# One table of sums in place of two tables of rows: scatters that add, and a shorter last stage

## The chip, the cores and the metric

The kernel runs on one NeuronCore of one Trainium2 chip. The metric is the device time of one execution in microseconds; three runs of the kernel before gave 1683.63, 1688.87 and 1695.46 us, median 1688.87. The profile is of a fourth execution, which took 1691.46 us.

In the rows, PE is TensorE, DVE is VectorE, ACT is ScalarE, POOL is GpSimd and SP is SyncE. A q behind a name (SPq, POOLq) is that engine's sequencer, which also issues DMAs.

## The reference

One transformer layer with adaptive modulation on x of shape (4, 1024, 256), all float32: 4096 tokens of 256 numbers. An attention half with 16 heads gives a new x. Then comes a mixture of 16 experts, which is the half that the change touches:

```python
logits = xf @ router_w.T + router_b
top_w, top_e = jax.lax.top_k(jax.nn.softmax(logits, axis=-1), 2)
top_w = top_w / jnp.sum(top_w, axis=-1, keepdims=True)
...                                # for each expert:
h = jax.nn.silu(xf @ W1.T) * (xf @ W3.T)
y = h @ W2.T
yn = (y - mu) / jnp.sqrt(var + LN_EPS) * gm + bt
acc = acc + coeff[:, None] * yn    # coeff: the token's weight for this expert, or 0
...
x = x + gb * out                   # gb: one row of 256 per batch
```

So each token is served by two experts, and its two weighted rows are added, multiplied by the batch's gate `gb` and added to the x after attention.

## The kernel before, in words

The program has three stages with a barrier of all engines behind each; each engine's instructions are written out by hand in order, and semaphores are the only links between engines.

**Attention and routing** (to about 1078 us). A table `SCHEDULE` of steps says which side work each engine puts between which of the 512 softmax steps. SP's part of it issues the loads of x, the copies that stack queries and keys, and the stores. The routing chooses two experts for each token, with a position in that expert's list. `send_rows` (POOL) then sends each token's row twice into a table `xs` in HBM, sorted by expert: k is 0 for the first and 1 for the second choice. Column `DEST` of the row that is sent holds the row number in the table of results `zs` where this result is to go, and column `WEIGHT` its weight. `iota` writes `DEST`, so that the second choice goes to the second half of `zs`: `base=(k * B + g) * T`. `zs` therefore has 2 x 4096 rows, and P = 128 spare rows for tiles that are not full.

**Experts** (about 1078 to 1649 us). 80 tiles of 128 sorted rows, in a loop unrolled by RING = 8. For each tile SP loads the rows (`xt`) and, where a tile begins a new expert, its weights; PE transposes and multiplies; ACT copies and applies SiLU; DVE multiplies and normalizes two tiles at a time into one of 4 buffers `yb`. POOL has the last part of each tile (lines 1398 to 1414): it waits for `y_normed` (from DVE), multiplies by `gm` (L1401), drains, adds `bt` (L1403), drains, multiplies by the weight (L1405), copies the destinations into `dest` (L1406), drains and raises `tile_done`, which lets SP load a tile 8 further on. It then waits for `y_stored` of the scatter before, raises `y_free` (L1411), which gives DVE a buffer back, and issues the scatter of the tile's 128 rows of 1 KB into `zs` (L1412). After the last scatter it waits until that has landed, and the barrier follows.

**The end** (about 1649 us to 1689.7 us). SP loads the first half of `zs` (`za`), ACT the second half (`zb`), 4 loads of 1 MB each. DVE makes three passes over 128 x 2048 numbers for each of the 4 batches: `za + zb` (L1453), times the gate (L1455), plus `res`, the x after attention (L1457). SP stores each batch when its third pass is done.

Of the kernel before, what the change touches and what calls it, by code (L numbers as in the profile page):

```python
# [5 lines left out]
ALU = mybir.AluOpType  # L6
# [7 lines left out]
P = 128  # L14
# [24 lines left out]
def adaln_kernel(nc, x, wq_t, wk_t, wv_t, wo_t, router_t, router_b, w1_t, w2_t, w3_t, ln_g, ln_b, c_t, wmod, out):  # L39
# [198 lines left out]
    XW = D + 16  # L238
    DEST = D
    WEIGHT = D + 1  # L240
    SPARE_ROW = 2 * B * T
    xs = nc.dram_tensor("xs", (E * CAP + P, XW), F32).ap()
    zs = nc.dram_tensor("zs", (2 * B * T + P, D), F32).ap()

    with ExitStack() as top:
        def tensor(ctx, name, shape, dt=F32):
# [36 lines left out]
        c_in = sem("c_in")  # L283
        zeros_set = sem("zeros_set")
        idle_stored = sem("idle_stored")
        silu_given = sem("silu_given")
        mods_ready = sem("mods_ready")
        mods_stored = sem("mods_stored")
# [50 lines left out]
        def send_rows(pool, g):  # L339

            pool.wait_ge(pos_ready, g + 1)
            for k in range(2):
                if g or k:
                    pool.wait_ge(sorted_out, 16 * NT * (2 * g + k))
                pool.iota(Hrows[:, :, DEST].bitcast(I32), [[1, NT]], base=(k * B + g) * T, channel_multiplier=NT)
                pool.tensor_copy(Hrows[:, :, WEIGHT], topw[:, g, :].rearrange("p (t s) -> p t s", s=2)[:, :, k])
                pool.drain()
                for t in range(NT):
                    pool.indirect_dma_start(  # L349
                        out=xs, out_offset=bass.IndirectOffsetOnAxis(ap=posb[:, t, k:k + 1], axis=0),  # L350
                        in_=Hrows[:, t, :], in_offset=None).then_inc(sorted_out, 16)

        attn = ExitStack()
        with attn:
# [77 lines left out]
            with nc.Block() as block:  # L432
                @block.sync
                def _(sp):
                    sp.dma_start(Xn[:, :, :], x[0].rearrange("(p t) d -> p t d", t=NT)).then_inc(next_in, 16)
                    sp.dma_start(wm, wmod.rearrange("(c p) n -> p c n", p=P)).then_inc(c_in, 16)
                    sp.dma_start(cT[:, :, :], c_t.rearrange("(c p) n -> p c n", p=P)).then_inc(c_in, 16)
                    for s, w in enumerate((wq_t, wk_t)):
                        sp.dma_start(w_in[:, :, s, :], w.rearrange("(c p) n -> p c n", p=P)).then_inc(weights_in, 16)
                    sp.dma_start(wv[:, :, :], wv_t.rearrange("(c p) n -> p c n", p=P)).then_inc(weights_in, 16)  # L440
                    sp.dma_start(wo[:, :, :], wo_t.rearrange("(c p) n -> p c n", p=P)).then_inc(weights_in, 16)
                    sp.dma_start(rw[:, :, :], router_t.rearrange("(c p) n -> p c n", p=P)).then_inc(weights_in, 16)
                    sp.dma_start(rb[:, :], router_b.rearrange("(a e) -> a e", a=1).to_broadcast((P, E))).then_inc(weights_in, 16)
                    sp.wait_ge(zeros_set, 1)
                    sp.dma_start(xs[IDLE_ROW:IDLE_ROW + P, :], padrow[:, :]).then_inc(idle_stored, 16)
                    sp.wait_ge(idle_stored, 16)
                    sp.wait_ge(mods_ready, 1)
                    sp.dma_start(mods.rearrange("b p n -> p b n"), mods_all.rearrange("p b m d -> p b (m d)")).then_inc(
                        mods_stored, 16)
                    sp.wait_ge(mods_stored, 16)  # L450

                    for step, what, g, i in SCHEDULE:
                        if what == "load":
                            sp.wait_ge(item_mm, ITEM["xt", g - 1, 3] + 1)
                            sp.wait_ge(row_stats, g)
                            sp.dma_start(Xn[:, :, :], x[g].rearrange("(p t) d -> p t d", t=NT)).then_inc(next_in, 16)
                            sp.dma_start(mod_a[:, :, :].rearrange("p m d -> p (m d)"), mods[g][:, 0:2 * D]).then_inc(
                                next_in, 16)
                        elif what == "stack":
                            sp.wait_ge(parts_ready, 2 * g + 2)  # L460
                            if g >= 2:
                                sp.wait_ge(scores_ready, STEPS * (g - 1) + 1)
                            for stack, table, low, landed in ((qS, Q_PARTS, 0, q_stacked), (kS, K_PARTS, 64, k_stacked)):
                                for at, part in enumerate(table):
                                    sp.dma_start(stack[at * DH:(at + 1) * DH, g % 2, :, :],
                                                 pq[low:low + 64, g % 2, part, :]).then_inc(
                                        landed, 16)
                        elif what == "kg":
                            sp.wait_ge(kg_ready, 2 * g + 2)
                            sp.wait_ge(zeros_set, 2)  # L470
                            if g >= 2:
                                sp.wait_ge(item_mm, ITEM["means", g - 2, 2 * NT - 1] + 1)
                            for h in range(HQ):
                                sp.dma_start(kgD[h:64:HQ, g % 2, h, :],
                                             kgp[64 + h:128:HQ, g % 2, :]).then_inc(kg_stacked[g % 2], 16)
                        elif what == "shift":
                            sp.wait_ge(shiftT_ready, g + 1)
                            sp.dma_start(qS[SHIFT:SHIFT + 1, g % 2, :, :], mT[:, :]).then_inc(shift_in, 16)
                        elif what == "loadx":
                            if g >= 1:  # L480
                                sp.wait_ge(sorted_out, 16 * 2 * NT * g)
                            sp.dma_start(Hs[:, :, :], x[g].rearrange("(p t) d -> p t d", t=NT)).then_inc(x_in, 16)
                            sp.dma_start(mod[:, :, :].rearrange("p m d -> p (m d)"), mods[g][:, 2 * D:5 * D]).then_inc(x_in, 16)
                        elif what == "res":
                            sp.wait_ge(x1_ready, g + 1)
                            sp.dma_start(x1s[g].rearrange("(p t) d -> p t d", t=NT), W[:, :, :]).then_inc(x1_stored, 16)
                    sp.wait_ge(x1_stored, 16 * B)

                @block.gpsimd
                def _(pool):  # L490
# [641 lines left out]
        with moe:  # L1132
# [67 lines left out]
            with nc.Block() as block:  # L1200
# [184 lines left out]
                def _(pool):  # L1385
# [10 lines left out]
                    with pool.Fori(0, SLOTS - RING + 1, RING) as i:  # L1396
                        for u in range(RING):
# [13 lines left out]
                            pool.sem_inc(y_free, 1)  # L1411
                            pool.indirect_dma_start(  # L1412
                                out=zs, out_offset=bass.IndirectOffsetOnAxis(ap=dest[:, u % 2:u % 2 + 1], axis=0),
                                in_=y, in_offset=None).then_inc(y_stored, 16)
                    pool.wait_ge(y_stored, 16 * SLOTS + 16)
            phase_end()


        z_in = [sem(f"z_in{b}") for b in range(B)]
        zb_in = [sem(f"zb_in{b}") for b in range(B)]  # L1420
        o_ready = sem("o_ready")
        o_stored = sem("o_stored")
        fin = ExitStack()
        with fin:
            za = tensor(fin, "za", [P, B, NT, D])
            zb = tensor(fin, "zb", [P, B, NT, D])

            def rows_of(k, b):
                return zs[(k * B + b) * T:(k * B + b + 1) * T, :].rearrange("(p t) d -> p t d", t=NT)

            with nc.Block() as block:
                @block.sync
                def _(sp):
                    for b in range(B):
                        sp.dma_start(za[:, b, :, :], rows_of(0, b)).then_inc(z_in[b], 16)
                    for b in range(B):
                        sp.wait_ge(o_ready, b + 1)
                        sp.dma_start(out[b].rearrange("(p t) d -> p t d", t=NT), res[:, b, :, :]).then_inc(o_stored, 16)
                    sp.wait_ge(o_stored, 16 * B)

                @block.scalar
                def _(act):
                    for b in range(B):
                        act.dma_start(zb[:, b, :, :], rows_of(1, b)).then_inc(zb_in[b], 16)

                @block.vector
                def _(dve):
                    dve.wait_ge(r_in, 16 * (B + 1))
                    for b in range(B):
                        dve.wait_ge(z_in[b], 16)  # L1450
                        dve.wait_ge(zb_in[b], 16)  # L1451
                        gate_of = gb[:, b, :].unsqueeze(1).to_broadcast((P, NT, D))
                        dve.tensor_tensor(za[:, b, :, :], za[:, b, :, :], zb[:, b, :, :], ALU.add)  # L1453
                        dve.drain()  # L1454
                        dve.tensor_tensor(za[:, b, :, :], za[:, b, :, :], gate_of, ALU.mult)  # L1455
                        dve.drain()  # L1456
                        dve.tensor_tensor(res[:, b, :, :], res[:, b, :, :], za[:, b, :, :], ALU.add).then_inc(o_ready, 1)  # L1457
            nc.all_engine_barrier()


# [32 lines left out]
```

## Time and profile before

| | |
|---|---|
| median of three runs | 1688.87 us |
| the profiled execution | 1691.46 us |
| its span (first to last instruction) | 1689.7 us |
| PE busy, ACT busy | 1331.1 us (79%), 796.0 us (47%) |
| DVE busy, POOL busy | 885.1 us (52%), 476.7 us (28%) |
| last stage, from its first load issued at 1649.41 us to the end of the span | 40.3 us |

Busy time is an average over three stages that are bound by different engines. So the profile is read stage by stage: for a stretch of time, which engines are busy, and for the instruction that ends last, which wait came before it. "Issue" as the cause of an idle time says that the engine waited for nothing that the profile shows. "Us to landing" of a DMA is the time from its issue until its semaphore rises.

### The profile page before, as it was taken

What the parts mean: (1) busy time and instruction counts of PE and PEld (TensorE: products, weight loads), DVE (VectorE), ACT (ScalarE), POOL (GpSimd) and SP (SyncE); (2) the same over time, 40 slices, a digit from 0 to 9 for tenths busy, and PEclk for the clock granted to TensorE, in tenths of its full rate; (3) what the DMA queues carried; (4) which work ended last, traced back from release to release, by engine and by line L of the source; (5) the groups of instructions that cost most, each with busy time, mean ns of one, the idle gap of its engine ahead of it and who ended that gap; (6) DMA issues with size and microseconds to landing.
All of it is one profiled execution on the core that took longest, in us unless ns stands there. A gap on an engine that the chain in (4) does not pass through costs nothing. (4 is left out here: it accounts for less than half of the span.)

```text
span 1689.7 us, 25211 instructions
## 1 busy us (share of the span) xinstructions
PE 1331.1 (79%) x6232; PEld 603.5 (36%) x6233; DVE 885.1 (52%) x2533; ACT 796.0 (47%) x1191; POOL 476.7 (28%) x655
## 2 busy tenths in 40 slices
PE   5447698799986999998989990169999998999920
PEld 2222233234321333333332240136555655556610
DVE  4565555644677456564555426514545554445526
ACT  1225667687666577775778862012222222222300
POOL 4002002000052030112212211314555555556650
PEclk9667799899998799998899995579999999999975
DMA  2133212230211244032331302234232234441327
GB/s 91 75 60 49 31 41 38 33 53 30 69 41 24 38 91 75 1 63 39 72 81 37 40 27 86 89 108 146 88 125 88 88 88 125 132 125 45 101 80 300
DMA packets 72034, 127.29 MB, mean 75 GB/s; under 512 B 10672, under 2 KB 42032, under 8 KB 68880
## 3 DMA queue, kind: packets, MB, share of 16 engines
q1 hardware_dynamic: 62112, 100.34, 24.9%
q0 software_dynamic: 6960, 19.54, 3.4%
q10 hardware_dynamic: 2880, 6.42, 1.0%
q8 instruction: 39, 0.64, 0.2%
q14 instruction: 43, 0.35, 0.1%
HBM read 184.45 MB, written 33.43 MB: 129 GB/s over the span
## 5 line engine op out<-in xcount | busy, mean ns | idle before, releaser
L655 ACT ACTIVATE probs<-ps 128x1024 f32<-128x1024 f32 x512 | 506.7, 1026 | 171.3 <-PE ps L778 167.0
L778 PE MATMUL ps<-qS,kS 97*128 97x512 bf16 x1024 | 317.9, 404 | 19.3 <-ACT probs L655 15.1
L793 PE MATMUL ps<-probs,vh 128*32 128x512 f32 x2048 | 292.0, 644 | 0.1
L1279 PE MATMUL ps<-w,xT 128*128 x640 | 290.7, 597 | 0.4 <-issue 0.4
L970 DVE TENSOR_REDUCE gmax<-ps 128x2 f32<-128x512 f32 x256 | 168.4, 687 | 187.2 <-PE ps L726 184.6
L778 PEld LDWEIGHTS ps<-qS,kS 97*128 97x128 bf16 x1024 | 83.1, 101 | 262.9 <-ACT probs L655 192.6
L1298 PE MATMUL ps<-w2b,hT 128*128 x640 | 156.8, 389 | 6.1 <-issue 4.5
L1279 PEld LDWEIGHTS ps<-w,xT 128*128 128x128 f32 x640 | 116.5, 192 | 117.2 <-issue 117.2
L1318 ACT ACTIVATE gate<-ps 128x512 f32<-128x512 f32 x80 | 47.8, 597 | 226.6 <-PE ps L1279 226.6
L1342 DVE TENSOR_TENSOR hh<-gate,ps 128x512 f32<-128x512 f32 x80 | 55.0, 687 | 168.8 <-ACT gate L1318 155.0
L726 PE MATMUL ps<-kgD,pq 97*128 97x512 bf16 x256 | 98.1, 414 | 53.8 <-DMA kgD<-kgp 27.6
L532 POOL TENSOR_TENSOR Xn<-Xn,mod_a 128x256 f32<-128x256 f32 x24 | 16.6, 734 | 434.9 <-DVEq L848 434.9
L1298 PEld LDWEIGHTS ps<-w2b,hT 128*128 128x128 f32 x640 | 118.0, 194 | 23.6 <-issue 10.2
L1412 POOL DMA_INDIRECT zs<-yb,dest x80 | 84.2, 1052 | 78.6 <-issue 78.6
L1403 POOL TENSOR_TENSOR yb<-yb,bt 128x256 f32<-128x256 f32 x80 | 58.4, 730 | 120.7 <-issue 120.7
L793 PEld LDWEIGHTS ps<-probs,vh 128*32 128x32 f32 x2048 | 41.6, 111 | 116.9 <-issue 101.1
L1405 POOL TENSOR_SCALAR yb<-yb,xt 128x256 f32<-128x256 f32 x80 | 75.5, 944 | 13.8 <-issue 13.8
L1322 ACT COPY hT<-ps 128x512 f32<-128x512 f32 x80 | 47.1, 588 | 67.5 <-PE ps L1289 67.5
L1264 PE MATMUL ps<-ident,xt 128*128 128x128 f32 x160 | 31.9, 281 | 57.3 <-DMA xt<-xs 57.3
L349 POOL DMA_INDIRECT xs<-Hrows,posb x64 | 64.0, 1000 | 26.5 <-issue 26.5
L1401 POOL TENSOR_TENSOR yb<-yb,gm 128x256 f32<-128x256 f32 x80 | 60.1, 751 | 39.3 <-DVEq L1358 37.8
L706 PE MATMUL ps<-wqk,rowsT 128*128 128x512 f32 x128 | 62.3, 619 | 7.4 <-DVEq L931 6.1
(238 smaller groups left out, 1535.9 us busy)
## 6 DMA issues: line engine op xcount, KB each, us to landing
w<-w_t SPq DMA_DIRECT2D x160, 512.0 KB
w2b<-w_t SPq DMA_DIRECT2D x80, 512.0 KB
qS<-pq SPq DMA_DIRECT2D x96, 128.0 KB
kS<-pq SPq DMA_DIRECT2D x96, 128.0 KB, 6.8
xt<-xs SPq DMA_DIRECT2D x80, 136.0 KB, 2.2
gm<-ln_g SPq DMA_DIRECT2D x80, 128.0 KB
bt<-ln_b SPq DMA_DIRECT2D x80, 128.0 KB
Xn<-x SPq DMA_DIRECT2D x4, 1024.0 KB, 4.9
```

What stands on the lines that cost most here:

```text
L349: pool.indirect_dma_start(out=xs, out_offset=bass.IndirectOffsetOnAxis(ap=posb[:, t, k:k + 1], axis=0), in_=Hrows[:, t, :], in_offset=None ...
L655: act.activation(probs[:, n % PSLOTS, :], ps[:, 2 * (n % 2):2 * (n % 2) + 2, :].rearrange("p a n -> p (a n)"), ACT.Exp, scale=SCALE).then_ ...
L706: last = pe.matmul(dst, rowsT[:, c, i * P:(i + 1) * P], wqk[:, c, :, :, :, :].rearrange("p k s c h -> p (k s c h)"), start=c == 0, stop=c ...
L726: last = pe.matmul(dst, pq[0:ROWS, g % 2, 0, t * P:(t + 1) * P], kgD[0:ROWS, g % 2, 2 * pair:2 * pair + 2, :].rearrange("p h n -> p (h n)" ...
L778: last = pe.matmul(ps[:, 2 * (n % 2) + half, :], kS[0:ROWS, g % 2, h, k * P:(k + 1) * P], qS[0:ROWS, g % 2, h, half * 512:(half + 1) * 512 ...
L793: last = pe.matmul(ps[32 * h:32 * h + 32, 4 + half, :], vh[:, b % 2, k, at:at + 32], probs[:, (kk * HQ + h) % PSLOTS, half * 512:(half + 1 ...
L970: dve.tensor_reduce(gmax[:, t, 2 * pair:2 * pair + 2], bank(what, g, i).rearrange("p (u n) -> p u n", u=2), AX, ALU.max).then_inc(dve_copi ...
L1279: last = pe.matmul(ps[:, 2 + 2 * (u % 2) + k, :], xT[:, u % 2, c * P:(c + 1) * P], w13[:, buf, (k * DC + c) * F:(k * DC + c + 1) * F], sta ...
L1298: last = pe.matmul(ps[:, 1, (u % 2) * D:(u % 2 + 1) * D], hT[:, u % 2, c * P:(c + 1) * P], w2b[:, buf, c * D:(c + 1) * D], start=c == 0, s ...
L1401: pool.tensor_tensor(y, y, gm[:, buf, :], ALU.mult)
L1405: pool.tensor_scalar(y, y, xt[:, u, WEIGHT:WEIGHT + 1], None, ALU.mult)
L1412: pool.indirect_dma_start(out=zs, out_offset=bass.IndirectOffsetOnAxis(ap=dest[:, u % 2:u % 2 + 1], axis=0), in_=y, in_offset=None).then_i ...
```

## The change

`zs` becomes one table of 4096 rows and the 128 spare ones. It is cleared once, by one DMA of zeros (4224 rows of 1 KB, from `padrow`) which SP issues behind the loads of batch 2 in the attention stage; SP waits for it at the end of that stage. Both choices of a token now carry the same destination, so `iota` runs once per batch. Each scatter adds to the rows that it finds (`compute_op=ALU.add`). In the last stage ACT's loads and the pass that added `za` and `zb` are gone; the other two passes and the stores run over half batches.

```diff
-    SPARE_ROW = 2 * B * T
+    SPARE_ROW = B * T
...
-    zs = nc.dram_tensor("zs", (2 * B * T + P, D), F32).ap()
+    zs = nc.dram_tensor("zs", (B * T + P, D), F32).ap()
...
-                pool.iota(Hrows[:, :, DEST].bitcast(I32), [[1, NT]], base=(k * B + g) * T, channel_multiplier=NT)
+                if k == 0:
+                    pool.iota(Hrows[:, :, DEST].bitcast(I32), [[1, NT]], base=g * T, channel_multiplier=NT)
...
+                            if g == 2:
+                                sp.dma_start(zs.rearrange("(n p) d -> p n d", p=P),
+                                             padrow[:, 0:D].unsqueeze(1).to_broadcast((P, B * NT + 1, D))).then_inc(
+                                    sums_cleared, 16)
...
                     sp.wait_ge(x1_stored, 16 * B)
+                    sp.wait_ge(sums_cleared, 16)
...
                             pool.indirect_dma_start(
                                 out=zs, out_offset=bass.IndirectOffsetOnAxis(ap=dest[:, u % 2:u % 2 + 1], axis=0),
-                                in_=y, in_offset=None).then_inc(y_stored, 16)
+                                in_=y, in_offset=None, compute_op=ALU.add).then_inc(y_stored, 16)
...
-                    for b in range(B):
-                        sp.wait_ge(o_ready, b + 1)
-                        sp.dma_start(out[b].rearrange("(p t) d -> p t d", t=NT), res[:, b, :, :]).then_inc(o_stored, 16)
+                    for b in range(B):
+                        rows = out[b].rearrange("(p t) d -> p t d", t=NT)
+                        for i in range(2):
+                            t = slice(i * half, (i + 1) * half)
+                            sp.wait_ge(o_ready, 2 * b + i + 1)
+                            sp.dma_start(rows[:, t, :], res[:, b, t, :]).then_inc(o_stored, 16)
...
-                @block.scalar
-                def _(act):
-                    for b in range(B):
-                        act.dma_start(zb[:, b, :, :], rows_of(1, b)).then_inc(zb_in[b], 16)
...
-                        dve.tensor_tensor(za[:, b, :, :], za[:, b, :, :], zb[:, b, :, :], ALU.add)
-                        dve.drain()
-                        dve.tensor_tensor(za[:, b, :, :], za[:, b, :, :], gate_of, ALU.mult)
-                        dve.drain()
-                        dve.tensor_tensor(res[:, b, :, :], res[:, b, :, :], za[:, b, :, :], ALU.add).then_inc(o_ready, 1)
+                        gate_of = gb[:, b, :].unsqueeze(1).to_broadcast((P, half, D))
+                        for i in range(2):
+                            t = slice(i * half, (i + 1) * half)
+                            dve.tensor_tensor(za[:, b, t, :], za[:, b, t, :], gate_of, ALU.mult)
+                            dve.drain()
+                            dve.tensor_tensor(res[:, b, t, :], res[:, b, t, :], za[:, b, t, :], ALU.add).then_inc(o_ready, 1)
```

Two places of the instruction streams change their order. On SP, in the attention stage, the clearing stands behind the two loads of batch 2 (`Xn`, `mod_a`) and ahead of the next copy into `qS`; first before, then with the change:

```order
L456 DMA Xn<-x 128x2048
L457 DMA mod_a<-mods 128x512
L478 DMA qS<-mT 1x4x1024
L465 DMA qS<-pq 16x4x1024 x6
L465 DMA kS<-pq 16x4x1024 x6
```

```order
L458 DMA Xn<-x 128x2048
L459 DMA mod_a<-mods 128x512
L462 DMA zs<-padrow 128x33x256
L484 DMA qS<-mT 1x4x1024
L471 DMA qS<-pq 16x4x1024 x6
```

One DMA of 128 x 33 rows is put in; nothing else of SP's work moves there. On DVE, at the end of the program, one batch was three passes over 2048 columns, and the next batch followed:

```order
L1453 TENSOR_TENSOR za<-za,zb 128x2048
L1455 TENSOR_TENSOR za<-za,gb 128x2048
L1457 TENSOR_TENSOR res<-res,za 128x2048
L1453 TENSOR_TENSOR za<-za,zb 128x2048
L1455 TENSOR_TENSOR za<-za,gb 128x2048
```

With the change a batch is two pairs of passes over 1024 columns:

```order
L1456 TENSOR_TENSOR za<-za,gb 128x1024
L1458 TENSOR_TENSOR res<-res,za 128x1024
L1456 TENSOR_TENSOR za<-za,gb 128x1024
L1458 TENSOR_TENSOR res<-res,za 128x1024
L1456 TENSOR_TENSOR za<-za,gb 128x1024
```

So 12 long passes became 16 short ones. POOL's loop over the tiles keeps its instructions and their order; only the kind of its DMA is another.

## Rows read from the trace of the kernel before

**Rows 1.** Busy time by stretch (us): PE, PEld, DVE, ACT, POOL; PE's clock, DMA share, GB/s.
```profile
1200.00:1300.00 100.00, 92.20 (x335) 56.06 (x335) 47.30 (x155) 26.35 (x54) 55.58 (x78) 0.97 0.37 117
1618.00:1649.00 31.00, 0.00 (x0) 0.00 (x0) 4.29 (x19) 0.35 (x1) 18.33 (x26) 0.57 0.07 25
1658.00:1664.00 6.00, 0.00 (x0) 0.00 (x0) 5.84 (x3) 0.00 (x0) 0.00 (x0) 0.50 1.02 426
```

**Rows 2.** Timeline of POOL over one tile: start us, us, instruction, [idle before <-releaser].
```profile
1561.76 1.04 POOL L1412 DMA_INDIRECT zs<-yb,dest  x1 [0.98 <-issue]
1562.83 0.76 POOL L1401 TENSOR_TENSOR yb<-yb,gm 128x256 f32<-128x256 f32 x1
1564.48 0.72 POOL L1403 TENSOR_TENSOR yb<-yb,bt 128x256 f32<-128x256 f32 x1 [0.90 <-issue]
...
1567.41 1.05 POOL L1412 DMA_INDIRECT zs<-yb,dest  x1 [0.98 <-issue]
```

**Rows 3.** Landing of the scatter issued at 1561.76 us, by its line.
```profile
DMA to landing us min/median/max: 2.5/2.5/2.5
```

**Rows 4.** The same for the scatter issued at 1601.84 us, and the add behind it on POOL.
```profile
DMA to landing us min/median/max: 6.7/6.7/6.7
...
1608.80 0.73 POOL L1403 TENSOR_TENSOR yb<-yb,bt 128x256 f32<-128x256 f32 x1 [5.14 <-issue]
```

**Rows 5.** Tile yb on POOL from 1154 us to the last scatter: instructions, idle time's causes, landing.
```profile
L1412 POOL DMA_INDIRECT zs<-yb,dest x79: 1045/1049/1198, 1153.4 to 1645.7; - x79
L1401 POOL TENSOR_TENSOR yb<-yb,gm x78: 733/752/760, 1154.9 to 1641.1; 128x256 f32<-128x256 f32 x78
...
  DVEq L1358: 0.4, 1
...
DMA to landing us min/median/max: 2.5/2.5/6.7
```

**Rows 6.** Groups on POOL, 1140 to 1650 us: count | busy us, mean ns | idle before.
```profile
L1403 POOL TENSOR_TENSOR yb<-yb,bt 128x256 f32<-128x256 f32 x80 | 58.4, 730 | 120.7 <-issue 120.7
```

**Rows 7.** Timeline of the last stage.
```profile
1649.41 2.02 ACTq L1444 DMA_DIRECT2D zb<-zs  x4
1657.23 2.29 DVE L1453 TENSOR_TENSOR za<-za,zb 128x2048 f32<-128x2048 f32 x1 [28.51 <-DMA zb<-zs]
1659.60 2.29 DVE L1455 TENSOR_TENSOR za<-za,gb 128x2048 f32<-128x2048 f32 x1
...
1682.78 2.29 DVE L1457 TENSOR_TENSOR res<-res,za 128x2048 f32<-128x2048 f32 x1
```

**Rows 8.** Landings by line: L1438 out, L456 x, L1225 xt, L1310 padding rows.
```profile
DMA to landing us min/median/max: 3.8/4.9/10.5
...
DMA to landing us min/median/max: 4.7/4.9/5.7
...
DMA to landing us min/median/max: 2.0/2.2/6.5
...
DMA to landing us min/median/max: 1.7/1.9/6.8
```

**Rows 9.** Instructions by line, ns min/median/max: a pass of 512 columns, and a direct DMA on POOL.
```profile
L1342 DVE TENSOR_TENSOR hh<-gate,ps x80: 686/687/689, 1122.2 to 1610.1; 128x512 f32<-128x512 f32 x80
...
L1395 POOL DMA_DIRECT2D zs<-padrow x1: 609/609/609, 1104.7 to 1104.7; - x1
```

**Rows 10.** Timeline of SP's queue around the loads of batch 2.
```profile
214.03 0.43 SPq L457 DMA_DIRECT2D mod_a<-mods  x1
243.57 0.68 SPq L478 DMA_DIRECT2D qS<-mT  x1
```

**Rows 11.** Timeline of POOL in `send_rows`, last batch, second choice.
```profile
1093.05 0.14 POOL L345 IOTA Hrows<- 128x8 int32 x1 [1.55 <-DMA xs<-Hrows,posb]
1093.13 0.19 POOL L346 COPY Hrows<-topw 128x8 f32<-128x8 f32 x1
```

More of the change, by code:

```diff
@@ L285, in adaln_kernel @@
         idle_stored = sem("idle_stored")
+        sums_cleared = sem("sums_cleared")
         silu_given = sem("silu_given")
@@ L1419, in adaln_kernel @@
         z_in = [sem(f"z_in{b}") for b in range(B)]
-        zb_in = [sem(f"zb_in{b}") for b in range(B)]
         o_ready = sem("o_ready")
@@ L1425, in adaln_kernel @@
             za = tensor(fin, "za", [P, B, NT, D])
-            zb = tensor(fin, "zb", [P, B, NT, D])
-            def rows_of(k, b):
-                return zs[(k * B + b) * T:(k * B + b + 1) * T, :].rearrange("(p t) d -> p t d", t=NT)
+            half = NT // 2
             with nc.Block() as block:
@@ L1434, in _ @@
                     for b in range(B):
-                        sp.dma_start(za[:, b, :, :], rows_of(0, b)).then_inc(z_in[b], 16)
+                        sp.dma_start(za[:, b, :, :], zs[b * T:(b + 1) * T, :].rearrange("(p t) d -> p t d", t=NT)).then_inc(
+                            z_in[b], 16)
                     for b in range(B):
-                        sp.wait_ge(o_ready, b + 1)
-                        sp.dma_start(out[b].rearrange("(p t) d -> p t d", t=NT), res[:, b, :, :]).then_inc(o_stored, 16)
-                    sp.wait_ge(o_stored, 16 * B)
-                @block.scalar
-                def _(act):
-                    for b in range(B):
-                        act.dma_start(zb[:, b, :, :], rows_of(1, b)).then_inc(zb_in[b], 16)
+                        rows = out[b].rearrange("(p t) d -> p t d", t=NT)
[3 more added lines that the diff above has]
+                            sp.dma_start(rows[:, t, :], res[:, b, t, :]).then_inc(o_stored, 16)
+                    sp.wait_ge(o_stored, 2 * 16 * B)
                 @block.vector
@@ L1450, in _ @@
                         dve.wait_ge(z_in[b], 16)
-                        dve.wait_ge(zb_in[b], 16)
-                        gate_of = gb[:, b, :].unsqueeze(1).to_broadcast((P, NT, D))
-                        dve.tensor_tensor(za[:, b, :, :], za[:, b, :, :], zb[:, b, :, :], ALU.add)
-                        dve.drain()
-                        dve.tensor_tensor(za[:, b, :, :], za[:, b, :, :], gate_of, ALU.mult)
-                        dve.drain()
-                        dve.tensor_tensor(res[:, b, :, :], res[:, b, :, :], za[:, b, :, :], ALU.add).then_inc(o_ready, 1)
+                        gate_of = gb[:, b, :].unsqueeze(1).to_broadcast((P, half, D))
[4 more added lines that the diff above has]
+                            dve.tensor_tensor(res[:, b, t, :], res[:, b, t, :], za[:, b, t, :], ALU.add).then_inc(o_ready, 1)
             nc.all_engine_barrier()
```

## The prediction, written before the changed kernel was run

> **What bounds the kernel now.** I read the busy time by stretch first. In the experts' stage PE looks like the bound: 92.20 of 100 us, POOL only 55.58 [rows 1]. But the stage does not end when PE ends. In its last 31 us PE does nothing at all and POOL is the engine that still works [rows 1]. So I went to POOL's timeline next.
>
> One tile takes POOL 5.65 us from scatter to scatter [rows 2]. The multiply by `gm` starts right behind the scatter's issue and ends at 1563.59; then POOL does nothing for 0.90 us, without a releaser that the profile shows, before the add of `bt` at 1564.48. Only a drain stands between the two. The scatter issued at 1561.76 landed after 2.5 us [rows 3], at 1564.26: the add starts 0.22 us behind the landing. The test of this is a scatter that lands late. The one issued at 1601.84 took 6.7 us [rows 4], so it landed at 1608.54, and the add started at 1608.80, after an idle time of 5.14 us. I compared the landing with the start of the add for each of the 79 scatters that have one behind them: the distance is between 0.20 and 0.29 us every time. The drain behind the multiply therefore ends only when the scatter before it has landed, and **the landing time of each scatter is a link of POOL's chain**, not something that runs beside it.
>
> Does anything else give POOL slack? If DVE were late, the multiply would wait for `y_normed`. From 1154 us on it does so once in 78 tiles, for 0.4 us [rows 5]. So from the second scatter (1153.4) to the last one (1645.7), 79 scatters [rows 5], POOL always has the next tile ready and its chain is what sets the end of the stage. PE, DVE and the weights run ahead of it. This is the reading on which the prediction rests: every 0.1 us on a scatter's landing costs 7.9 us.
>
> The last stage is a chain on DVE: it waits for the first `zb`, then makes passes without a gap from 1657.23 to 1685.07 [rows 7]; behind it the last store lands after 3.8 us [rows 8].
>
> **The change, part by part.**
>
> *The last stage (gain).* Three terms. First load: today DVE starts 7.82 us behind the issue at 1649.41, since two loads share the DMA engines [rows 7]; a load of x of the same 1 MB lands 4.9 us behind its issue [rows 8]. Gain 7.82 - 4.9 = 2.9 us. Passes: 12 of 2.29 us with the small steps between them make 27.84 us [rows 7]. A pass of 512 columns takes 0.69 us [rows 9], so a column costs (2.29 - 0.69) / 1536 = 1.04 ns and a pass of 1024 columns 1.22 us. A mult and an add, with the 0.08 us gap behind a drain and the 0.08 us overlap where there is none (both from the starts in rows 7, the second from 27.84 us less 12 x 2.29 us and the eight gaps), take 2.44 us; eight pairs take 19.5 us. Gain 8.3 us. A batch then lasts 4.9 us on DVE, and 1 MB at the 426 GB/s that the loads reach [rows 1] takes 2.5 us, so loads stay ahead. Last store: half the bytes, 0.52 MB at 426 GB/s is 1.2 us less. Sum: **12.4 us less**, and by how far the stores that queue behind the loads might hold it up, 9 to 13.
>
> *The clearing.* 4224 rows of 1 KB are 4.33 MB, 10 us at 426 GB/s. It stands behind the two loads that POOL needs next, and SP issues nothing else until 243.57, 29 us later [rows 10]. Cover: that idle queue. If rows of 1 KB went at a third of that rate the DMA would end about in time (30 us); at a quarter (41 us) it would hold the copy into `qS` by some 11 us. I take 0, with 0 and 11 us as ends. The wait at the end of the stage comes over 800 us later.
>
> *The `iota` that is left out.* It stands ahead of a copy that starts 0.08 us behind it [rows 11], once on a path to the end (last batch). Gain 0.1 us.
>
> *The scatters that add (cost).* No row shows such a DMA, so the price is bounded. Below: the addition does all that the plain scatter does and reads the old row besides, so I exclude a gain: 0. Above: the rows are read first by a load of their own, as the load of `xt` (128 rows of 1088 bytes from HBM, 2.2 us [rows 8]), and only then written: 2.2 us. Between them I build it of three pieces. More bytes: 131 KB more to read, 0.3 us at 426 GB/s [rows 1]. Reading HBM rather than SBUF: the load of `xt` lands after 2.2 us and the store of an equal block, the padding rows, after 1.9 [rows 8]: 0.3 us. More descriptors to write on POOL, where a scatter takes 1.05 us [rows 5] and a direct DMA 0.61 [rows 9]: the 0.44 us between them is what 128 single rows cost, of which I take half, 0.2, for a third list beside the two that a plain copy needs. Together **0.8 us**. It is nearer the lower end because the extra reading is inside a DMA whose issue and completion are paid already. 79 x 0.8 = **63.2 us more**, all on the path. What hid it would be slack on POOL, and there is none.
>
> The Trainium skill, page "Collectives: The Full Stack", section "The bandwidth ceiling: the fold count and why AG ≠ RS ≠ AR", says that an addition inside a DMA is slower than a copy because it needs two source reads, and not because the adding takes cycles. No run here shows that yet; by that rule alone the time would be that of the third rival below.
>
> *Sum.* 1691.46 - 12.4 - 0.1 + 63.2 = 1742.2 us against the profiled execution, which stands 2.6 us above the median of the runs: **1740 us**, 3% slower. With a price between 0.4 and 1.4 us per scatter the same sum gives 1708 to 1787 us; that is the likeliest case's own range. Chance 0.48.
>
> **The rivals.**
>
> *The addition is free: not slower.* If the landing stays at 2.5 us, only the gains remain: 1688.9 - 12.5 = 1676 us, 0.7% faster. For it: 1.05 of the 2.5 us are the issue on POOL [rows 5], the rest is mostly the way there and back that both kernels pay, and the bytes are few. Against it: there is one more read from HBM in each row's way. The point that decides is 12.5 / 79 = 0.16 us per scatter; below it the kernel is faster than before. Chance 0.08.
>
> *The whole read goes ahead of the write: far slower.* 2.2 us per scatter: 79 x 2.2 = 174, so 1688.9 - 12.5 + 174 = 1850 us. For it: the add can't start before the old row has come. Against it: rows of one scatter don't depend on one another, so their reads may overlap. Chance 0.17 for a price from 1.4 us to this and beyond.
>
> *Only the bytes count.* 0.3 us per scatter: 79 x 0.3 = 24, so 1688.9 - 12.5 + 24 = 1700 us, 0.7% slower and within what can be told from no change. For it: the DMA engines are busy only 0.37 of the time in this stage [rows 1]. Chance 0.13, for prices from 0.16 to 0.37 us.
>
> *Late scatters get twice as late.* POOL's idle time ahead of the add is 120.7 us over 80 tiles [rows 6]; at 0.90 us each it would be 72. The other 48.7 us belong nearly all to 15 scatters that land after 4.8 to 6.7 us, as that of [rows 4]. These are issued just after `tile_done` has let SP load a new expert's weights, so they share the DMA engines with 1.5 MB. If reading and writing both queue behind those, the 48.7 us come again: 1740 + 49 = 1789 us. Against it: read and write of a row may wait in the same turn. Chance 0.10.
>
> The remaining 0.04 is for a time over 1% better than before, which would need a gain that I can't name.
>
> **Chances and range.** A measurement of this kernel can tell about 1% (17 us) from no change. Slower by over 1% needs a price above (12.5 + 17) / 79 = 0.37 us: forecast, full read and late scatters, 0.48 + 0.17 + 0.10 = 0.75. Within 1%: 0.08 + 0.13 = 0.21. Faster: 0.04. The range reaches from 1686 us (a price just under the point that decides) to 1850 us (the full read); outside lie the wholly free addition, and prices or late scatters beyond the full read, together under 0.2.
>
> **What the new profile would show.** Landing of the scatters: median 3.3 us where I am right, 2.5 in the first rival, 4.7 in the second. The add of `bt` still starts 0.2 to 0.3 us behind each landing; if instead POOL's idle time there stayed at 0.9 us with longer landings, my reading of the drain is wrong and the wait for `y_stored` would be the one to look at, which stands 3 us later in the tile and so would hide a price up to 3 us. The wait of DVE for `y_free` (L1411), which is 5 us in all now, becomes frequent, and gaps open on PE. The last stage lasts 28 us instead of 40.3. The clearing lands before 243 us. The prediction would be wrong above all through the price, for which I have only neighbours: 0.1 us off is 8 us. A fall of PE's clock, when its gaps grow, would not matter unless PE became slower than POOL's 7.1 us per tile (492 us over 78 tiles now [rows 5], plus 0.8).

## The result, and the profile after

The changed kernel takes 1801.8 us (median of four runs, 1795.43 to 1807.56), against 1690.95 us for the kernel before (four runs). The ratio is 1.0667, 95% interval 1.0635 to 1.0700: **6.7% slower**. The direction was forecast, and the time lies in the range (1686 to 1850); the size was not: 50 us of loss were forecast and 111 us came, more than the likeliest case's own range (1708 to 1787 us) allowed.

The profiled execution took 1807.56 us, 116.1 us more than that of before; its span is 1805.8 us. The last stage got shorter, so the experts' stage has to have grown. Busy time by stretch of the changed kernel, in the columns of [rows 1]:

```profile
1200.00:1300.00 100.00, 79.82 (x269) 48.09 (x268) 38.85 (x127) 21.65 (x44) 51.64 (x62) 0.91 0.35 88
1740.00:1777.00 37.00, 0.00 (x0) 0.00 (x0) 3.94 (x15) 0.00 (x0) 21.11 (x26) 0.50 0.19 21
1777.00:1806.00 29.00, 0.00 (x0) 0.00 (x0) 18.97 (x16) 0.00 (x0) 0.00 (x0) 0.50 0.75 290
```

In the stretch in which PE was busy 92.20 of 100 us [rows 1] it is busy 79.82, and its granted clock, which changes between full speed (2.4 GHz) and half (1.2 GHz), is 0.91 in the mean instead of 0.97; POOL finishes fewer instructions (62 for 78). The second and third stretch lie inside longer ones: PE's last matmul ends at 1731.36 us (1617.68 before) and the last scatter lands at 1777.04 (1648.17), so POOL goes on alone for 45.7 us instead of 30.5. All of this is one thing, and POOL's timeline shows it. One tile of the changed kernel, and the landing of the scatter at its head:

```profile
1601.97 1.62 POOL L1419 DMA_INDIRECT zs<-yb,dest  x1 [0.98 <-issue]
1603.06 1.31 POOL L1408 TENSOR_TENSOR yb<-yb,gm 128x256 f32<-128x256 f32 x1
1606.48 0.73 POOL L1410 TENSOR_TENSOR yb<-yb,bt 128x256 f32<-128x256 f32 x1 [2.12 <-issue]
...
1609.41 1.62 POOL L1419 DMA_INDIRECT zs<-yb,dest  x1 [0.97 <-issue]
...
DMA to landing us min/median/max: 4.3/4.3/4.3
```

Against [rows 2, 3]: 7.44 us from scatter to scatter instead of 5.65; the issue takes 1.62 us instead of 1.05, the multiply beside it 1.31 instead of 0.76, and the landing 4.3 us instead of 2.5. The add of `bt` starts at 1606.48, 0.21 us behind the landing at 1606.27. Over the 79 scatters with an add behind them that distance is 0.19 to 0.30 us, as it was before.

The whole stage shows it in two groups: all scatters by their line, with the landings of all 80, and the drain that stands between the multiply and the add (columns: count, ns min/median/max, first and last start).

```profile
L1419 POOL DMA_INDIRECT zs<-yb,dest x80: 1617/1622/1677, 1142.9 to 1773.2; - x80
...
DMA to landing us min/median/max: 3.7/4.2/8.4
...
L1409 POOLq DRAIN  x80: 1573/3660/7792, 1138.2 to 1767.0; - x80
```

The same drain in the kernel before, by its own line:

```profile
L1402 POOLq DRAIN  x80: 1557/1962/6188, 1142.7 to 1640.6; - x80
```

Median 3.66 us for 1.96: each tile's drain is 1.70 us longer, and 79 times that is 134 us.

### The profile page after: what moved, and what is told of

The parts are those of the page before. It is cut to its first block and busy times, and to the rows that moved or that the text cites. A ratio compares the mean times of both kernels' runs of the same rounds, so it can differ in the third digit from the quotient of the medians.

```text
span 1805.8 us, 25210 instructions
## 1 busy us (share of the span) xinstructions
PE 1364.9 (76%) x6232; PEld 618.0 (34%) x6233; DVE 881.3 (49%) x2537; ACT 799.2 (44%) x1191; POOL 523.5 (29%) x651
## 5 line engine op out<-in xcount | busy, mean ns | idle before, releaser
L1305 PE MATMUL ps<-w2b,hT 128*128 x640 | 177.2, 426 | 14.3 <-issue 12.4
L1419 POOL DMA_INDIRECT zs<-yb,dest x80 | 129.9, 1624 | 77.4 <-issue 77.4
L1305 PEld LDWEIGHTS ps<-w2b,hT 128*128 128x128 f32 x640 | 128.7, 212 | 44.4 <-issue 26.9
L733 PE MATMUL ps<-kgD,pq 97*128 97x512 bf16 x256 | 97.9, 413 | 54.1 <-DMA kgD<-kgp 27.8
L1271 PE MATMUL ps<-ident,xt 128*128 128x128 f32 x160 | 36.4, 313 | 128.7 <-DMA xt<-xs 128.6
L1408 POOL TENSOR_TENSOR yb<-yb,gm 128x256 f32<-128x256 f32 x80 | 106.0, 1325 | 37.5 <-DVEq L1365 37.5
L1375 DVE BATCH_NORM_STATS2 ystat<-ysb 128x6 f32<-128x256 f32 x80 | 30.1, 418 | 140.2 <-ACT ysb L1334 139.9
L1321 ACT COPY xT<-ps 128x256 f32<-128x256 f32 x80 | 29.6, 370 | 132.1 <-PE ps L1271 132.0
L1271 PEld LDWEIGHTS ps<-ident,xt 128*128 128x128 f32 x160 | 20.4, 152 | 182.3 <-DMA xt<-xs 127.0
## 6 DMA issues: line engine op xcount, KB each, us to landing
zs<-padrow SPq DMA_DIRECT2D x1, 4224.0 KB, 19.2
```

The costliest lines, as they stand in the source:

```text
L733: last = pe.matmul(dst, pq[0:ROWS, g % 2, 0, t * P:(t + 1) * P], kgD[0:ROWS, g % 2, 2 * pair:2 * pair + 2, :].rearrange("p h n -> p (h n)" ...
L1271: last = pe.transpose(ps[:, 0, (u % 2) * D + c * P:(u % 2) * D + (c + 1) * P], xt[:, u, c * P:(c + 1) * P], ident[:, :])
L1305: last = pe.matmul(ps[:, 1, (u % 2) * D:(u % 2 + 1) * D], hT[:, u % 2, c * P:(c + 1) * P], w2b[:, buf, c * D:(c + 1) * D], start=c == 0, s ...
L1408: pool.tensor_tensor(y, y, gm[:, buf, :], ALU.mult)
L1419: pool.indirect_dma_start(out=zs, out_offset=bass.IndirectOffsetOnAxis(ap=dest[:, u % 2:u % 2 + 1], axis=0), in_=y, in_offset=None, comput ...
```

## Experiments

Two theories stood against each other over why the landing costs time. **A**: a drain on GpSimd ends only when the scatter in flight has landed, so the landing is a link of GpSimd's chain. **C**: it is not the drain; the multiply's result itself is late, or GpSimd can do nothing while its scatter is in flight. Against A's sum stood **B**: part of the loss comes from elsewhere in the change. And of the price of an addition it was open what it goes by.

### The addition taken out (e1_plain)

A token then keeps only one of its two experts' rows; its time is read for the chain, not for the result.

```diff
-                                in_=y, in_offset=None, compute_op=ALU.add).then_inc(y_stored, 16)
+                                in_=y, in_offset=None).then_inc(y_stored, 16)
```

> The changed kernel with the scatters made plain again (no addition, so a token keeps only one of its two experts' rows); the one table, the clearing and the short last stage stay. Theory A (the whole loss is the longer landing of each adding scatter, a link of GpSimd's chain): landings back to a median of 2.5 us, about 5.65 us from scatter to scatter, and the time is that of the kernel before less the gain at the end, about 1691 - 12 = 1677 us. Theory B (part of the loss comes from elsewhere: the clearing, or the destinations that both choices share): over 1695 us though landings are 2.5 us.

Measured: 1675.46 us, ratio to the kernel before 0.9904 (0.9881 to 0.9926). The landings and the drain:

```profile
DMA to landing us min/median/max: 2.5/2.5/6.6
...
L1409 POOLq DRAIN  x80: 1185/1989/5969, 1138.1 to 1636.9; - x80
```

So the rest of the change is a gain of about 1%, and one word in the scatter turns it round: 1801.8 - 1675.5 = 126 us, where 79 times the difference of the drains (3.660 - 1.989 = 1.671 us) is 132. The two profiled executions (1807.56 and 1675.15) differ by 132.4. B is out: clearing, shared destinations and the short last stage cost nothing that can be seen.

### One drain replaced by a semaphore (e2_first_drain)

```diff
-                            pool.tensor_tensor(y, y, gm[:, buf, :], ALU.mult)
-                            pool.drain()
+                            pool.tensor_tensor(y, y, gm[:, buf, :], ALU.mult).then_inc(y_scaled, 1)
+                            pool.wait_ge(y_scaled, i + u + 1)
                             pool.tensor_tensor(y, y, bt[:, buf, :], ALU.add)
                             pool.drain()
```

> The changed kernel with the first of GpSimd's three drains per tile, the one between the multiply by gm and the add of bt, replaced by a semaphore that the multiply itself raises; the two other drains stay. Theory A (a drain on GpSimd ends only when the scatter in flight has landed, wherever the drain stands): the idle time before the add of bt falls from about 1.9 us to 0.2, the one before the multiply by the weight grows from 0.17 to about 1 us, since the next drain now meets the landing; about 0.85 us less per tile, 80 tiles: 1802 - 67 = about 1735 us. Theory C (it is not the drain: the multiply's own result is late, or GpSimd can do nothing while its scatter is in flight): the semaphore is raised as late as the drain ended, idle time before the add as before, about 1800 us.

Measured: 1734.46 us, 67 us less than the changed kernel. One tile on POOL:

```profile
1601.46 1.62 POOL L1422 DMA_INDIRECT zs<-yb,dest  x1 [0.98 <-issue]
1602.53 1.34 POOL L1411 TENSOR_TENSOR yb<-yb,gm 128x256 f32<-128x256 f32 x1
1604.03 0.72 POOL L1413 TENSOR_TENSOR yb<-yb,bt 128x256 f32<-128x256 f32 x1 [0.16 <-POOL yb L1411]
1605.74 0.94 POOL L1415 TENSOR_SCALAR yb<-yb,xt 128x256 f32<-128x256 f32 x1 [0.98 <-issue]
```

The multiply's result was not late: the add now starts 0.16 us behind it, while the scatter is still in flight. The wait has moved to the next drain, ahead of L1415, where 0.98 us stand instead of 0.17. This is A and rules out C in both its forms.

### All three drains replaced (e3_no_drain_add, e4_no_drain_before)

Each of the three operations raises a semaphore, and the next one waits for it; `tile_done`, `y_stored`, `y_free` stay as they were. In the changed kernel (e3):

```diff
-                            pool.tensor_tensor(y, y, gm[:, buf, :], ALU.mult)
-                            pool.drain()
-                            pool.tensor_tensor(y, y, bt[:, buf, :], ALU.add)
-                            pool.drain()
-                            pool.tensor_scalar(y, y, xt[:, u, WEIGHT:WEIGHT + 1], None, ALU.mult)
-                            pool.tensor_copy(dest[:, u % 2:u % 2 + 1], xt[:, u, DEST:DEST + 1].bitcast(U32))
-                            pool.drain()
+                            pool.tensor_tensor(y, y, gm[:, buf, :], ALU.mult).then_inc(y_scaled, 1)
+                            pool.wait_ge(y_scaled, i + u + 1)
+                            pool.tensor_tensor(y, y, bt[:, buf, :], ALU.add).then_inc(y_shifted, 1)
+                            pool.wait_ge(y_shifted, i + u + 1)
+                            pool.sem_inc(y_passed, 1)
+                            pool.tensor_scalar(y, y, xt[:, u, WEIGHT:WEIGHT + 1], None, ALU.mult).then_inc(y_weighted, 1)
+                            pool.tensor_copy(dest[:, u % 2:u % 2 + 1], xt[:, u, DEST:DEST + 1].bitcast(U32)).then_inc(y_weighted, 1)
+                            pool.wait_ge(y_weighted, 2 * i + (2 * u + 2))
```

> The changed kernel with all three drains per tile on GpSimd replaced by semaphores that the instructions themselves raise; the scatters still add, and each still waits for the landing of the one before. Theory A: landings stay at about 4.2 us, but lie beside GpSimd's arithmetic; from scatter to scatter it takes at most the landing plus the wait and what stands ahead of the issue, 4.2 + 0.2 + 1.0 = 5.4 us, less than TensorE's 5.82 us per tile. TensorE then sets the stage, it ends some 30 us behind TensorE's last matmul, and the time is about 1668 us (1655 to 1690), below the kernel before. Theory C: about 1800 us.

The same edit in the kernel before (e4):

> The kernel before (two tables, plain scatters, two loads and three passes at the end) with all three drains per tile on GpSimd replaced by semaphores. Theory A: about 0.9 us less per tile and 4 us less behind late scatters, so GpSimd falls below TensorE's 5.82 us per tile and keeps no backlog; the backlog of some 12 us at the end of the stage goes: about 1678 us. The gain over the kernel before is far smaller than e3's over the changed kernel, since TensorE becomes the bound in both. Theory C: 1690 us as before.

Measured: e3 1660.51 us, ratio to the kernel before 0.9824 (0.9798 to 0.9851); e4 1657.72 us, 0.9785 (0.9759 to 0.9812). Both are faster than both kernels; between the two the intervals overlap. One tile of e3 and one of e4 on POOL:

```profile
1509.28 1.62 POOL L1424 DMA_INDIRECT zs<-yb,dest  x1 [0.95 <-POOL dest L1418]
1510.36 1.31 POOL L1412 TENSOR_TENSOR yb<-yb,gm 128x256 f32<-128x256 f32 x1
1511.83 0.72 POOL L1414 TENSOR_TENSOR yb<-yb,bt 128x256 f32<-128x256 f32 x1 [0.16 <-POOL yb L1412]
...
1514.78 1.62 POOL L1424 DMA_INDIRECT zs<-yb,dest  x1 [0.95 <-POOL dest L1418]
```

```profile
1508.30 1.05 POOL L1417 DMA_INDIRECT zs<-yb,dest  x1 [0.97 <-POOL dest L1411]
1509.38 0.75 POOL L1405 TENSOR_TENSOR yb<-yb,gm 128x256 f32<-128x256 f32 x1
1510.28 0.72 POOL L1407 TENSOR_TENSOR yb<-yb,bt 128x256 f32<-128x256 f32 x1 [0.16 <-POOL yb L1405]
...
1513.24 1.04 POOL L1417 DMA_INDIRECT zs<-yb,dest  x1 [0.97 <-POOL dest L1411]
```

A tile takes POOL 5.50 us with additions (7.44 with drains) and 4.94 without (5.65), where it doesn't wait for DVE. The landing, still 4.2 us in e3 (median), lies beside the arithmetic and is mostly hidden.

e3 kept its number, though one step of it failed. TensorE was to set the stage; in e3 POOL still does: behind the first tile it waits for DVE only 1.6 us in all, and the late scatters make its mean tile 6.04 us. In e4 it waits for DVE 57.3 us, and its mean tile, 5.79 us, goes by PE. e4 missed its own number by 20 us (1658 for 1678): I had credited it with the end of the backlog only. In e4 PE is busy all the time in a stretch in which it was busy 92.20 of 100 us before [rows 1]:

```profile
1200.00:1300.00 100.00, 100.00 (x381) 62.27 (x381) 44.09 (x176) 29.27 (x61) 61.03 (x87) 1.00 0.38 120
```

GpSimd's late `tile_done` had held back the loads for PE as well: in the kernel before PE waits for `xt` 11 times, 17.1 us in all, in e4 never, and its last matmul ends at 1586.37 us instead of 1617.68. e3 does not win although its last stage is 12 us shorter: its last matmul ends 8 us later than e4's, and the last scatter lands 27.8 us behind that, for 20.9 in e4. Each scatter there still has to land before the next one is issued, and 15 late ones hold POOL for 53.9 us, where e4 loses 23.8 us; the waits ahead of the scatter, e3 and then e4:

```profile
POOL zs L1424 <- DMA zs<-yb,dest: 53.9, 15, 5.4
```

```profile
POOL zs L1417 <- DMA zs<-yb,dest: 23.8, 12, 3.9
```

### The put-off drain (e9_drain_per_turn_before, e10_drain_per_turn_add)

In e4 the last scatter had landed at about 1607.3 us, yet the loads of the last stage were issued only at 1615.7. Between them stands the drain at the stage's barrier: 7.3 us in e4 and 4.6 us in e3, where the kernel before has 0.14 us. By the barrier's line, e4 and then the kernel before:

```profile
L1204 POOLq DRAIN  x1: 7344/7344/7344, 1607.4 to 1607.4; - x1
```

```profile
L1200 POOLq DRAIN  x1: 137/137/137, 1648.3 to 1648.3; - x1
```

And e3:

```profile
L1211 POOLq DRAIN  x1: 4562/4562/4562, 1622.5 to 1622.5; - x1
```

So both kernels got one drain back per eight tiles, at a point at which nothing is in flight:

```diff
                             pool.wait_ge(y_stored, 16 * (i + u) + 16)
                             pool.sem_inc(y_free, 1)
+                            if u == RING - 1:
+                                pool.drain()
```

> e4 (the kernel before, its drains on GpSimd replaced by semaphores) with one drain put back per eight tiles, behind the wait for the landing of the scatter before, where nothing is in flight. In e4 the drain at the stage's barrier took 7.3 us although the last scatter had landed 0.1 us before it; with a drain per tile it took 0.14 us. Theory backlog (a drain on GpSimd works off something that scatters leave behind, and it is put off when there are no drains): each of the ten drains takes a part of the 7.3 us, beside TensorE's longer tiles, and the last one is short; the time is 5 to 7 us below e4, about 1651 us. Theory fixed (a first drain costs that much however many scatters came before): ten drains of some 7 us put GpSimd behind TensorE, and the time is above e4's, 1665 us or more.

> e3 (the changed kernel, its drains on GpSimd replaced by semaphores) with one drain put back per eight tiles, behind the wait for the landing of the scatter before. In e3 the drain at the stage's barrier took 4.6 us behind the last landing. Theory backlog: that drain goes, but GpSimd has little room here (5.5 us per tile against TensorE's 5.82, and late landings besides), so of the 4.6 us some 0 to 4 are gained: 1656 to 1661 us. Theory fixed: slower than e3 by tens of us.

Measured: e9 1650.04 us (six runs, 1646.16 to 1657.48), ratio to the kernel before 0.9764 (0.9734 to 0.9794): the fastest of all. Its ten drains, and the one at the barrier:

```profile
L1418 POOLq DRAIN  x10: 707/707/1385, 1182.7 to 1600.2; - x10
...
L1204 POOLq DRAIN  x1: 123/123/123, 1604.3 to 1604.3; - x1
```

Nine of 0.71 us and the first of 1.39 are 7.7 us, where one drain took 7.3: a drain takes 0.08 to 0.09 us for each DMA that GpSimd has issued since the drain before. Behind the nine stand 8 scatters each; behind the first 16 DMAs (7 scatters, the store to the spare rows and the last 8 of `send_rows`), behind e4's one 89. e10's drains, behind scatters that add, took the same. Here this lies in POOL's slack: its waits for DVE behind the first tile fall from 57.3 us in e4 to 43.2. "Fixed" is out. Against e4 the medians say 8 us less, but the two come from different series of runs and their intervals overlap; what is sure is the short drain at the barrier.

e10 took 1663.71 us (six runs, 1651.29 to 1672.15), ratio 0.9827 (0.9783 to 0.9871): no gain over e3, with runs that spread over 21 us, and 3 us above the 1656 to 1661 expected, which this spread can't tell apart. Its last drain is short too (0.12 us), but POOL has no room for the ten others: its idle time ahead of the scatters grows from 116.8 us in e3 to 127.8. Why e3's one drain took 4.6 us and not 7 behind the same 89 DMAs is open; by 0.08 us for each it would have been 7.

### What the price of an addition goes by (e5 to e8)

Scatters of the changed kernel with half of each row, or with half of the rows, plain and adding; the other half of the results is left out. Here is e6; e8 takes `dest[0:P // 2, ...]` and `y[0:P // 2, :]` instead, and e5 and e7 are e6 and e8 without `compute_op`.

```diff
-                                out=zs, out_offset=bass.IndirectOffsetOnAxis(ap=dest[:, u % 2:u % 2 + 1], axis=0),
-                                in_=y, in_offset=None, compute_op=ALU.add).then_inc(y_stored, 16)
+                                out=zs.rearrange("n (a d) -> (n a) d", a=2), out_offset=bass.IndirectOffsetOnAxis(ap=dest[:, u % 2:u % 2 + 1], axis=0),
+                                in_=y[:, 0:D // 2], in_offset=None, compute_op=ALU.add).then_inc(y_stored, 16)
```

> The changed kernel whose scatters send only the first 128 of each row's 256 numbers, as plain writes into rows of 512 bytes (the other half of each result is left out): the base for the next run. Landing 2.3 to 2.5 us, issue on GpSimd 1.05 us; the time about 1660 to 1675 us.

> The same with adding scatters. A whole row's addition costs 1.7 us of landing (4.2 for 2.5). Theory bytes (the old rows have to be read, and the cost goes by what is read): the surcharge halves, landing about 0.85 us above the run before, 3.3 us, and the time 67 us above it. Theory rows (the cost goes by the number of rows, as more descriptors and packets): surcharge 1.6 to 1.7 us, landing about 4.1 us, the time some 130 us above the run before.

> The changed kernel whose scatters send whole rows of 1 KB but only the first 64 of a tile's 128 rows, as plain writes (half of the results are left out): base for the next run. Landing 2.1 to 2.5 us; issue shorter than 1.05 us.

> The same with adding scatters. Theory bytes and theory rows both let the surcharge halve, to about 0.85 us of landing above the run before (of it 0.3 on GpSimd's issue, for 0.57 with 128 rows); time 67 us above it. If the surcharge stays at 1.7 us, it is a fixed price of an adding DMA, whatever it carries (theory fixed).

Measured, one run each; landing, issue and drain are medians over 80 scatters in us:

| scatter of | landing plain, adding | issue plain, adding | drain plain, adding | time plain, adding |
|---|---|---|---|---|
| 128 rows of 1 KB (e1, after) | 2.5, 4.2 | 1.05, 1.62 | 1.99, 3.66 | 1675.5, 1801.8 (medians) |
| 128 rows of 512 B (e5, e6) | 2.4, 3.8 | 1.05, 1.62 | 1.82, 3.26 | 1661.95, 1773.34 |
| 64 rows of 1 KB (e7, e8) | 2.4, 3.8 | 0.98, 1.48 | 1.86, 3.25 | 1658.68, 1771.14 |

The surcharge on the drain is 1.67 us for the whole block, 1.43 with half of the bytes and 1.39 with half of the rows. Halving the block in either way takes off about 0.25 us, so by a straight line through two sizes only some 0.5 us of the 1.67 scale with what is sent. The other 1.1 us or so are a **fixed price of a DMA that adds**. None of the three theories holds alone; "fixed" is nearest. The times follow the drains: 79 x 1.43 = 113 us (111.4 measured), 79 x 1.39 = 110 (112.5).

The packet records of the traces (a packet is what a DMA engine moves at one time) say where this price lies. Medians over the 65 scatters of each run that don't land late, in us, each time plain, adding:

| scatter of | from the issue to the first row's packet | from there to the end of the last row's packet | from there to the landing |
|---|---|---|---|
| 128 rows of 1 KB (e1, after) | 1.62, 2.69 | 0.52, 1.14 | 0.38, 0.33 |
| 128 rows of 512 B (e5, e6) | 1.62, 2.68 | 0.36, 0.76 | 0.38, 0.34 |
| 64 rows of 1 KB (e7, e8) | 1.54, 2.74 | 0.46, 0.68 | 0.38, 0.35 |

The fixed part stands ahead of the first packet: 1.07, 1.06 and 1.19 us. Of the 1.07, 0.57 are GpSimd's longer issue and 0.50 pass between the end of the issue and the packet. What scales is the moving of the rows. The queue's bytes below are the same with and without addition, so these records don't show the reading of the old rows; whether that read fills the 0.50 us is open.

The packets also say what is done differently. The queue of the software DMAs in e1, in the changed kernel, and in e8 (packets, MB, share of the DMA engines):

```profile
q0 software_dynamic: 6960, 19.54, 3.5%
```

```profile
q0 software_dynamic: 14640, 19.54, 5.5%
```

```profile
q0 software_dynamic: 9520, 14.30, 3.8%
```

7680 packets more for 80 scatters on 16 engines are 6 more for each, that is 9 instead of 3: one of 1 KB for each of an engine's 8 rows and one of 4 bytes, where the plain scatter has two of 4 KB and one of 4 bytes. With 64 rows it is (9520 - 5680) / 1280 = 3 more, with the 5680 packets of e7. So the packets go by rows, but the time mostly doesn't.

## Why the prediction missed, step by step

**Right: what bounds the kernel.** The landing of each scatter is a link of POOL's chain, through the drain, and there is no slack. e2 showed the drain, and e1 that the loss is 79 times the landing's surcharge, to 6 us in 132.

**Wrong: the price of an addition, by half.** The step was the sum of three pieces: more bytes 0.3, reading HBM rather than SBUF 0.3, descriptors 0.2, together 0.8 us. It measured 1.67 us: 0.57 on GpSimd's issue, where I had 0.2, and 1.1 us in the DMA itself, where I had 0.6 (0.5 of it ahead of the first packet, 0.6 in moving the rows). I had argued that the price lies near the lower end "because the extra reading is inside a DMA whose issue and completion are paid already". The runs say the opposite: most of it is a second fixed price, the 1.1 us of issue and start ahead of the first packet, which is there with half of the bytes too. The upper bound, a whole load of its own (2.2 us), was the nearer neighbour. The 1.67 us lie outside the forecast's own band (0.4 to 1.4 us) and in that of the second rival (from 1.4 us, chance 0.17); the landing of 4.2 us stands nearer its 4.7 than the 3.3 forecast. Whether that rival's mechanism is what happens, a read of all old rows ahead of the write, no run shows. With 1.67 in the place of 0.8 the sum gives 1691.46 - 12.5 + 132 = 1811 us, against 1807.56 for the profiled execution. No other term has to move.

On the issue the Trainium skill says, in "DMA: Bandwidth & Descriptors", section "SWDGE vs HWDGE vs iDMA", that descriptors of DMAs issued from GpSimd are computed by a program on its cores. The trace agrees as far as it goes: with the addition the issue grows from 1.05 to 1.62 us, and the multiply beside it from 0.75 to 1.32; what GpSimd does in that time no run shows.

**Wrong: "only the bytes count".** The rule of the Trainium skill, page "Collectives: The Full Stack", section "The bandwidth ceiling: the fold count and why AG ≠ RS ≠ AR", that an addition costs its second source read, is stated there for large transfers; by it alone the price would have been the 0.3 us of that rival, by my estimate. The trace does not agree here: the measured 1.67 us are more than five times that, and in blocks of 128 KB only some 0.5 us of them go by what is sent.

**Right: the last stage.** 27.9 us from the first load's issue (1777.95) to the end of the span, for 28 forecast and 40.3 before. DVE starts 4.92 us behind the issue instead of 7.82, and its sixteen passes of 1.22 us end 19.6 us later:

```profile
1777.95 2.15 SPq L1438 DMA_DIRECT2D za<-zs  x4
1782.87 1.22 DVE L1456 TENSOR_TENSOR za<-za,gb 128x1024 f32<-128x1024 f32 x1 [30.32 <-DMA za<-zs]
1784.17 1.22 DVE L1458 TENSOR_TENSOR res<-res,za 128x1024 f32<-128x1024 f32 x1
...
1801.21 1.23 DVE L1458 TENSOR_TENSOR res<-res,za 128x1024 f32<-128x1024 f32 x1
```

**Right: the clearing costs nothing**, with less room than forecast. It lands 19.2 us behind its issue at 209.41, where I took 10; the next issue on that queue is at 238.47, 10 us later. By the packet records its rows wait behind the loads issued just before and move from 215.5 to 228.2 us: 4.33 MB in 12.7 us, 340 GB/s for the 426 I took.

**Right: no doubling of late scatters.** Fifteen land after 7.0 to 8.4 us, 7.5 in the mean: 3.3 us over the median, as the 3.2 before.

**Right, but without effect: the back-pressure.** DVE's wait for `y_free`, 5 us in all before, is now

```profile
  POOLq L1418: 56.3, 24
```

and gaps open on PE: it waits for `xt` 36 times, 88.2 us in all, for 11 times and 17.1 us before. Both follow POOL and add nothing to its chain.

## What to carry to other kernels

Where an engine issues DMAs in a loop and drains between its own operations, compare the landing of each DMA with the end of the next drain: if they move together, the transfer is not beside the work but in it, and every change of the DMA's kind is paid once per turn. A semaphore raised by the operation itself orders the same two operations without waiting for the DMA, and here it is worth more (2.1% alone, 2.4% with a rare drain) than all that the change could save without the price of the addition (about 1%, e1). An operation that no row shows was here better priced by the nearest whole transfer than by its pieces, since the fixed part is what the pieces left out.

## What the runs showed of the hardware that I had not expected

- A drain on GpSimd waits for the landing of the scatter in flight (79 of 79 times the add behind it starts 0.2 to 0.3 us after the landing, in both kernels). It then takes 0.08 to 0.09 us for each DMA that GpSimd has issued since the last drain: 0.71 us behind 8, 1.39 behind 16, 7.3 behind 89. One drain does not fit: 4.6 us behind 89 in e3.
- A scatter that adds costs 1.67 us more than a plain one for 128 rows of 1 KB, and still 1.4 us more for half of that. Some 1.1 us of it pass before the first row's packet, 0.5 to 0.57 of them on GpSimd's issue. It sends 9 packets per DMA engine instead of 3.
